# Mamba and expert block on one core: the drive rows in PSUM, the C product and the softplus product on GpSimd, the third convolution on TensorE

**Trace summary.** One profiled execution on the slowest core, in us unless ns is written; L12 is line 12 of the kernel. 1 busy time (PEld: TensorE's weight loads), 2 busy tenths in 40 slices (PEclk: granted clock), 3 DMA queues, 4 the chain that ended last, 5 costly groups with the idle time before them and its releaser, 6 DMA issues. The chain is left out here.

```text
span 1222.9 us, 18513 instructions
## 1 busy us (share of the span) xinstructions
PE 1014.3 (83%) x6422; PEld 915.5 (75%) x6422; DVE 1021.6 (84%) x1024; ACT 779.6 (64%) x2092; POOL 565.0 (46%) x192
## 2 busy tenths in 40 slices
PE   3978779898897979788897798965899449999997
PEld 2856668777776867787786787855788339999996
DVE  2668999999999999999999999899975665665563
ACT  0377998798869869787977986875461103333332
POOL 1003555455445454545545545444542056666664
PEclk8967899999988999999899899887888659999999
DMA  8240332223322223222233222330341912223232
GB/s 196 62 158 1 108 123 77 76 83 108 116 79 76 77 84 137 88 76 79 77 99 131 76 77 76 104 117 31 128 127 31 290 36 41 40 39 42 43 40 26
DMA packets 40454, 106.21 MB, mean 87 GB/s; under 512 B 10413, under 2 KB 27583, under 8 KB 32190
## 3 DMA queue, kind: packets, MB, share of 16 engines
q1 hardware_dynamic: 30718, 95.60, 24.3%
q0 software_dynamic: 9520, 9.61, 5.5%
q10 hardware_dynamic: 144, 0.07, 0.0%
HBM read 96.01 MB, written 8.44 MB: 85 GB/s over the span
## 5 line engine op out<-in xcount | busy, mean ns | idle before, releaser
L1417 POOL TENSOR_TENSOR work<-work 128x1974 f32<-128x1974 f32 x96 | 417.6, 4351 | 511.4 <-DVE work L1110 511.4
L502 ACT ACTIVATE work<-acts,negA 128x140 f32<-128x140 f32 x1536 | 474.0, 399 | 31.9 <-DVE work L1103 31.7
L1103 DVE TENSOR_TENSOR_SCAN work<-work,px 128x2256 f32<-128x2256 f32 x96 | 465.2, 4846 | 13.9 <-ACT work L502 11.7
L764 PE MATMUL px<-work,ident 128*128 128x141 f32 x2672 | 372.2, 300 | 6.1 <-POOL work L1417 6.0
L764 PEld LDWEIGHTS px<-work,ident 128*128 128x128 f32 x2672 | 364.2, 206 | 8.5 <-POOL work L1417 8.0
L1090 DVE TENSOR_TENSOR px<-acts,work 128x2256 f32<-128x2256 f32 x96 | 241.0, 2511 | 2.9
L677 PE MATMUL pg<-xT,work 96*128 (+1 forms) x360 | 105.8, 441 | 25.8 <-ACT acts L459 14.7
L1401 POOL DMA_INDIRECT out<-acts,xp_w x43 | 88.5, 2058 | 75.4 <-DMA out<-acts,xp_w 65.1
L677 PEld LDWEIGHTS pg<-xT,work 96*128 96x128 f32 x360 | 70.7, 206 | 46.9 <-issue 30.8
L757 PE MATMUL px<-acts,diagD 128*128 128x141 f32 x192 | 49.0, 341 | 68.0 <-DVE acts L1128 68.0
L631 ACT ACTIVATE acts<-pg,acts 128x128 f32<-128x128 f32 x132 | 38.9, 365 | 103.1 <-PE pg L954 103.1
(11 more groups left out here) (165 smaller groups left out, 1097.0 us busy)
## 6 DMA issues: line engine op xcount, KB each, us to landing
work<-bc_rows SPq DMA_DIRECT2D x64, 1128.0 KB, 8.4
work<-in_W2b SPq DMA_DIRECT2D x8, 579.0 KB, 10.3
work<-in_W1T SPq DMA_DIRECT2D x8, 576.0 KB, 9.7
work<-in_patches SPq DMA_DIRECT2D x1, 2304.0 KB, 23.2
out<-h SPq DMA_DIRECT2D x1, 1440.0 KB
normalised<-acts SPq DMA_DIRECT2D x2, 480.0 KB
work<-in_patches SPq DMA_DIRECT2D x1, 768.0 KB, 8.0
work<-in_b SPq DMA_DIRECT2D x8, 96.0 KB, 11.0
```

The costliest lines, as they stand in the source:

```text
L502: last = nc.scalar.activation(rows[:, n, t0:t1], delta[:, s, m, b * L + t0:b * L + t1], ACT.Exp, scale=negA[:, d, m, n:n + 1])
L764: end = nc.tensor.matmul(dst, ident[:, :], X[:, k % 3, n * L:(n + 1) * L], start=False, stop=(n == cm - 1), skip_group_check=True)
L1103: nc.vector.tensor_tensor_scan(x, dec, add, 0.0, ALU.mult, ALU.add).then_inc(scan_d, 1)
L1417: nc.gpsimd.tensor_tensor(x, x, bc[:, b % 2, 1, 0:o], ALU.mult).then_inc(hc_pool, 1)
```

**Old kernel.**

| what | value |
| --- | --- |
| time, median of 3 runs | 1223.33 us (1221.7 to 1230.63) |
| the profiled execution | 1224.97 us |
| its span in the trace | 1222.9 us |
| GpSimd's C products, first to last start | 98.9 to 933.1 us |
| VectorE busy, 574 to 680 us | 104.67 of 106 us |
| TensorE busy, 574 to 680 us | 92.32 of 106 us |
| ScalarE busy, 574 to 680 us | 89.00 of 106 us |
| GpSimd busy, 574 to 680 us | 55.05 of 106 us |
| VectorE's waits, 90 to 940 us | for TensorE's sums 19.4 + 2.2 us, for ScalarE's decays 11.7 us |

**Reference program.**

```python
def _mamba(x, in_w, conv_w, conv_b, xproj_w, dt_w, dt_b, Alog, Dskip, out_w):
    u, z = jnp.split(jnp.einsum('bld,ed->ble', x, in_w), 2, axis=-1)
    u = silu(causal depthwise conv of u over 4 steps, + conv_b)
    dt, Bm, Cm = jnp.split(jnp.einsum('bld,ed->ble', u, xproj_w), [DT_RANK, DT_RANK + D_STATE], axis=-1)
    delta = softplus(einsum('blr,dr->bld', dt, dt_w) + dt_b)
    A = -jnp.exp(Alog)
    dA = jnp.exp(jnp.einsum('bld,dn->bldn', delta, A))
    dBu = jnp.einsum('bld,bln,bld->bldn', delta, Bm, u)
    # per step: h = dA_t * h + dBu_t;  y = einsum('bdn,bn->bd', h, C_t)
    y = (ys + u * Dskip) * silu(z)
    return jnp.einsum('bld,od->blo', y, out_w)

h = concat(layernorm(patch projection of x), txt)        # 16 sequences of 64 + 77 rows, 192 wide
h = h + forward mamba(layernorm(h)) + mamba on the reversed sequence, reversed back
h = h + top-2-of-8 expert feed-forward(layernorm(h))
```

**Patch.**

- The drive multiply no longer reads du from SBUF. Before every second one VectorE copies the du rows of the next two steps (2 x 141 elements) to a free part of a PSUM bank, and the multiply reads them there.
- GpSimd multiplies all 16 states by C, directly after the scan; VectorE does none of it, but for 10 states of the very last step.
- The softplus product (du = delta * u) moves from VectorE to GpSimd, ahead of its C product of step 9. VectorE's softplus addition moves from step 9 to step 8. ScalarE's side of the softplus (its logarithm stands after the decays of step 9) stays where it is.
- The third block of the convolution goes to TensorE like the other two, at step 3; its output is copied by ScalarE at step 4, and its diagonal weights are made by ScalarE at step 2. VectorE's three taps and ScalarE's first tap go away.
- The two parts of the output projection move one step later on TensorE (from steps 3 and 4 to step 4 and the head of step 5), and VectorE's first addition of its result from step 3 to step 4.

```diff
@@ -37,13 +37,13 @@
 RANK = D // 16
 XP = RANK + 2 * NS
 GB = 4
-CM = 14
+CM = NS
 CM_LAST = 6
 GT = GB * L
 HG = GT // 2
 NG = BATCH // GB
 GTILES = GT // TP
-CP = 2
+CP = MD
 KI = GB * MD
 CW = NS * L
 PADL = L + 6
...
@@ -189,6 +189,7 @@
         pg = ctx.enter_context(nc.psum_tensor("pg", [128, 2, 512], F32))
         inc = px[:, 0:5, :].rearrange("p a n -> p (a n)")[:, 0:CW]
         py = px[:, 5, 0:MD * L]
+        drive = px[:, 4, CW - 4 * 512:CW - 4 * 512 + 2 * L].rearrange("p (s t) -> p s t", s=2)
         pair = (pg, px[:, 4:6, :])
 
         scratch = nc.dram_tensor("bc_rows", (2 * NG, GB, 2 * NS, L), F32, kind="Internal").ap()
...
@@ -264,6 +264,10 @@
             return CM_LAST if last and k == KI - 1 else CM
 
 
+        def place(k):
+
+            return k % 2 if k // 2 % 3 != 1 else 1 - k % 2
+
         def of_batch(x, b):
 
             return x[:, :, b * L:(b + 1) * L]
...
@@ -310,8 +314,6 @@
             def load_chunk(g, d, b):
                 it, s = 2 * g + d, b % 2
                 need(sp, dbu_d, KI * it + MD * (b - 2) + MD)
-                apart(sp)
-                need(sp, hc_vec, KI * it + MD * (b - 2) + MD)
                 apart(sp)
                 need(sp, hc_pool, KI * it + MD * (b - 2) + MD)
                 apart(sp)
...
@@ -415,39 +416,26 @@
             def copy_u(it, m, src=pg):
 
                 act.wait_ge(u_mm, MD * it + m + 1)
-                if m < CP:
-                    need(act, conv_mm, CP * (it - 1) + m + 1)
-                else:
-                    need(act, conv_d, it)
+                need(act, conv_mm, CP * (it - 1) + m + 1)
                 nc.scalar.activation(upad[:, m, :, 3:3 + L].rearrange("p (a b) t -> p a b t", a=2),
                                      src[:, :, 0:HG].rearrange("p a (b t) -> p a b t", b=2), ACT.Copy).then_inc(u_cp, 1)
 
-            def first_tap(it, s, d):
-
-                m, o = CP, 0 if d == 0 else 6
+            def conv_taps(it, d, m):
+
+                need(act, conv_mm, CP * it + m // 2)
+                for k in range(4):
+                    last = nc.scalar.activation(diag_conv[:, m % 2, k, :], ident[:, :], ACT.Copy, scale=conv_w[:, d, m, k:k + 1])
+                last.then_inc(taps_rdy, 1)
+
+            def copy_conv(it, s, d, m, src=pg):
+
+                act.wait_ge(conv_mm, CP * it + m + 1)
                 need(act, du_d, it - 1)
-                need(act, dA_rdy, KI * (it - 1))
-                act.wait_ge(u_cp, MD * (it + 1))
-                nc.scalar.activation(delta[:, s, m, :].rearrange("p (b t) -> p b t", b=GB), upad[:, m, :, o:o + L], ACT.Identity,
-                                     bias=chan[:, d, 0, m:m + 1], scale=conv_w[:, d, m, 0:1]).then_inc(tap_act, 1)
-
-            def conv_taps(it, d):
-
-                need(act, conv_mm, CP * it)
-                for m in range(CP):
-                    for k in range(4):
-                        last = nc.scalar.activation(diag_conv[:, m, k, :], ident[:, :], ACT.Copy, scale=conv_w[:, d, m, k:k + 1])
-                last.then_inc(taps_rdy, 1)
-
-            def copy_conv(it, s, d, m, src=pg):
-
-                act.wait_ge(conv_mm, CP * it + m + 1)
                 nc.scalar.activation(halves(delta[:, s, m, :]), src[:, :, 0:HG], ACT.Identity, bias=chan[:, d, 0, m:m + 1]).then_inc(c_cp, 1)
 
             def silu_u(it, s):
 
                 act.wait_ge(c_cp, CP * (it + 1))
-                act.wait_ge(conv_d, it + 1)
                 need(act, op_mm, 2 * (it - 1))
                 nc.scalar.activation(us[:, s], delta[:, s], ACT.Silu).then_inc(us_rdy, 1)
 
...
@@ -507,15 +495,16 @@
 
                 if k == 0:
                     copy_u(it + 1, 0)
-                    conv_taps(it + 1, e)
+                    conv_taps(it + 1, e, 0)
+                    conv_taps(it + 1, e, 1)
                 if k == 1:
                     copy_u(it + 1, 1)
                     copy_u(it + 1, 2)
-                    first_tap(it + 1, e, e)
                 if k == 2:
                     copy_conv(it + 1, e, e, 0)
-                if k == 3:
-                    copy_conv(it + 1, e, e, 1)
+                    conv_taps(it + 1, e, 2)
+                if k in (3, 4):
+                    copy_conv(it + 1, e, e, k - 2)
 
             def late_steps(it, k, e):
 
...
@@ -697,17 +688,17 @@
 
             def conv(it, d, m, dst=pg):
 
+                pe.wait_ge(taps_rdy, CP * it + m + 1)
                 if m == 0:
-                    pe.wait_ge(taps_rdy, it + 1)
                     pe.wait_ge(u_cp, MD * it + (2 if begins(it) else 3))
-                elif begins(it):
+                elif m == 1 and begins(it):
                     pe.wait_ge(u_cp, 3)
                 else:
-                    pe.wait_ge(c_cp, CP * it + m)
+                    pe.wait_ge(c_cp, CP * it + (m - 1 if begins(it) else m))
                 for half in range(2):
                     for k in range(4):
                         o = k if d == 0 else 6 - k
-                        last = nc.tensor.matmul(dst[:, half, 0:HG], diag_conv[:, m, k, :],
+                        last = nc.tensor.matmul(dst[:, half, 0:HG], diag_conv[:, m % 2, k, :],
                                                 upad[:, m, 2 * half:2 * half + 2, o:o + L], start=(k == 0), stop=(k == 3))
                 last.then_inc(conv_mm, 1)
 
...
@@ -756,7 +747,8 @@
                     need(pe, y_part, GB * it + b)
                 nc.tensor.matmul(dst, diagD[:, d, m, :], us[:, d, m, b * L:(b + 1) * L],
                                  start=(m == 0), stop=False, skip_group_check=True)
-                pe.wait_ge(hc_vec, KI * it + k + 1)
+                if cm < NS:
+                    pe.wait_ge(hc_vec, 1)
                 for n in range(cm, NS):
                     nc.tensor.matmul(dst, ident[:, :], X[:, k % 3, n * L:(n + 1) * L], start=False, stop=False, skip_group_check=True)
                 pe.wait_ge(hc_pool, KI * it + k + 1)
...
@@ -812,12 +804,12 @@
                     proj_u(*n, 1)
                 if k == 1 and late:
                     proj_u(*n, 2)
-                if k in (1, 2) and late:
+                if k in (1, 2, 3) and late:
                     conv(it + 1, e, k - 1)
-                if prev and k == 3 and late:
+                if prev and k == 4 and late:
                     pe.wait_ge(c_cp, CP * (it + 2))
                     out_proj(it - 1, e, 0)
-                if prev and k == 4 and late:
+                if prev and k == 5 and not late:
                     pe.wait_ge(h_add, 2 * it - 1)
                     out_proj(it - 1, e, 1)
 
...
@@ -1059,18 +1051,6 @@
             last.then_inc(diag_rdy, 1)
 
 
-            def conv(it, s, d):
-
-                m = CP
-                dve.wait_ge(tap_act, it + 1)
-                dst = delta[:, s, m, :].rearrange("p (b t) -> p b t", b=GB)
-                for k in range(1, 4):
-                    o = k if d == 0 else 6 - k
-                    if k > 1:
-                        dve.wait_ge(tap_d, 2 * it + k - 1)
-                    nc.vector.scalar_tensor_tensor(dst, upad[:, m, :, o:o + L], conv_w[:, d, m, k:k + 1], dst, ALU.mult, ALU.add)\
-                        .then_inc(conv_d if k == 3 else tap_d, 1)
-
             by_state = lambda x: x.rearrange("p (n t) -> p n t", n=NS)
 
             def zero_column(it, d, k):
...
@@ -1079,15 +1059,22 @@
                 need(dve, scan_d, KI * it + k - 1)
                 nc.vector.memset(by_state(dA[:, k, :])[:, :, t0:t0 + 1], 0.0).then_inc(zero_col, 1)
 
-            def mult_b(it, s, k):
-
-                b, m = k // MD, k % MD
+            def copy_drive(it, s, k):
+
                 if k == 0:
                     dve.wait_ge(du_d, it + 1)
+                need(dve, dbu_d, KI * it + k)
+                x0, x1 = sorted(GB * (i % MD) + i // MD for i in (k, k + 1))
+                nc.vector.tensor_copy(drive, du[:, s].rearrange("p m (b t) -> p (m b) t", b=GB)[:, x0:x1 + 1:x1 - x0, :]).then_inc(drive_cp, 1)
+
+            def mult_b(it, s, k):
+
+                b, m = k // MD, k % MD
+                dve.wait_ge(drive_cp, KI // 2 * it + k // 2 + 1)
                 if m == 0:
                     dve.wait_ge(bc_ld[b % 2], 64 * it + 32 * (b // 2) + 32)
                 need(dve, scan_d, KI * it + k)
-                nc.vector.tensor_tensor(by_state(inc), du[:, s, m, b * L:(b + 1) * L].unsqueeze(1).to_broadcast([128, NS, L]),
+                nc.vector.tensor_tensor(by_state(inc), drive[:, place(k), :].unsqueeze(1).to_broadcast([128, NS, L]),
                                         by_state(bc[:, b % 2, 0, :]), ALU.mult).then_inc(dbu_d, 1)
 
             def scan(it, d, k):
...
@@ -1113,12 +1100,6 @@
 
                 dve.wait_ge(sp_rdy, it + 1)
                 nc.vector.scalar_tensor_tensor(delta[:, s], du[:, s], 0.0, delta[:, s], ALU.max, ALU.add).then_inc(delta_d, 1)
-
-            def softplus_mult(it, s):
-
-                dve.wait_ge(delta_d, it + 1)
-                dve.wait_ge(us_rdy, it + 1)
```

(84 more changed lines are left out.)

**Predicted.** VectorE was taken to bound the eight iterations: 30 us gained over seven, about 33 us of logarithm waits, other waits cancelling and a few us given back at head and ends made about 1221 us, range 1202 to 1244 us.

**Effect.** Run time went up by 1.9%.

The changed kernel takes 1249.72 us (median of 4 runs, 1246.32 to 1252.5) beside 1225.54 us for the kernel before in the same set of runs. The ratio is 1.0193 with a 95% interval of 1.0145 to 1.0242, so the change makes the kernel slower by about 2%. That lies above the predicted range.

The account below looks back on a forecast made before the run.

Parts of the forecast that it names:

- the early addition and its price: Softplus addition after scan 8: VectorE waits 4.5 to 5 us per iteration for ScalarE's logarithm, about 33 us.
- room on GpSimd: GpSimd's C product fills 5.0 us of a 7.7 us step, plus 3.8 us for the softplus product once an iteration.
- no hindrance of the drive multiply: GpSimd's C product overlaps the drive multiply, which has one operand in PSUM; neither was expected to slow the other.
- the step that set a gain of about the same size, and more, against this wait: Net 4.3 us per iteration off VectorE, 30 us over seven, plus a few us elsewhere, against about 33 us of waiting.
- The other waits would cancel: VectorE's other waits: perhaps 2 us more at step 4 for the output projection, about as much less from earlier GpSimd products.
- The head, the last iteration and the rest would give back 5 us: Outside the seven iterations: iterations without a successor, the head and shorter steps give back a few us.
- The first iteration would come out about even: Iteration 0: 4.7 us of waiting set against 4.3 us gained on VectorE.
- The C product's removal: Twelve C products leave VectorE per iteration, about 0.2 us gained each, as their 0.44 us overlap their neighbours.
- The softplus addition kept at 1.9 us: VectorE's softplus addition, moved to after scan 8, was taken to last 1.9 us still.
- The removal of the three taps: Three convolution taps leave VectorE in each iteration, a gain of 3 x 0.80 us.
- The named way to the slower side: Drive multiply takes 0.3 us longer beside GpSimd, 96 times: 29 us, ending near 1250 us; slower by over 1% had 0.30.

**Why the prediction was wrong.**

**The main cause of the slowdown is the softplus addition, moved one step ahead of ScalarE's logarithm that it needs.** VectorE, the bounding engine, stands 4.4 us for it in each of seven iterations, 30.8 us in all. With this addition put back after scan 9, and the softplus product on GpSimd one step later, the changed kernel takes 1216.66 us and is 0.7% faster than before (ratio 0.993, 0.9902 to 0.9958). The same early addition as the only edit to the kernel before takes it to 1254.01 us, 2.3% slower (1.0191 to 1.027), with 32.2 us of this wait. So the loss goes when the early addition is taken out of the changed kernel, and comes when it alone is put into the kernel before.

**What held: the early addition and its price.** The prediction saw that the logarithm stays behind the decays of step 9, read from the trace of before that it ends 4.8 us after scan 8, and foresaw 33 us of waiting, where 30.8 us came. The chain from the output projection's addition after scan 5 to the logarithm, which it took as 30 us, is 28.4 to 31.7 us long before and 28.4 to 30.3 us after (iterations 1 to 6).

**What held: room on GpSimd, and no hindrance of the drive multiply.** The multiply takes 2513 ns beside GpSimd against 2511 ns alone. With du read from SBUF instead, the multiply or GpSimd's product takes 7.3 us, whichever starts second, and the kernel takes 1421 us. The Trainium skill, SBUF — State Buffer, section "Who interferes with whom", says that a VectorE instruction with two inputs in SBUF contends with a GpSimd instruction that reads SBUF, that the lock is exclusive, and that the order of issue decides who blocks; these two lengths agree with each of the three.

**What failed: the step that set a gain of about the same size, and more, against this wait.** The prediction reached 1221 us by setting 30 us of work taken off VectorE, "a few us" from the head and the ends of the loop (5 us, by its sum), and other waits that cancel, against the 33 us. All that the change does besides the early addition is worth 9.9 us (1226.51 - 1216.66), not some 35. These terms of the sum missed; the sizes are from the profiled executions:

- *The other waits would cancel.* It expected 2 us of wait per iteration for the later output projection, and as much back from other waits. In iterations 1 to 6 the wait came nearly as foreseen, 10.9 us in six times, and part of it came back: VectorE's waits for ScalarE's decays and for TensorE's sums fell there from 13.8 to 7.5 us. But in iteration 0, where no output projection stands, the same waits grew from 5.3 to 12.0 us. Over all eight iterations they went from 33.3 us (19.4 + 11.7 + 2.2) to 34.6 us (18.7 + 14.2 + 1.7), so that nothing was left to set against the 10.9 us. With these 1.3 us this is the largest miss, some 12 us. An earlier product on GpSimd couldn't give back much: from 150 to 880 us TensorE waited for it 4.5 us in five times before, and 1.8 us once after. What lengthened the waits in iteration 0 stays open.
- *The head, the last iteration and the rest would give back 5 us.* The first scan starts 4.4 us later (95.35 against 90.99), as the third convolution now passes through TensorE and ScalarE in the head: with the convolution and the output projection in their old places it starts at 91.2 us, and with only the softplus addition and product put back still at 94.5 us. The last iteration took 0.9 us more and the rest 1.2 us less. In all 4 us were lost instead.
- *The first iteration would come out about even* (4.7 us of waiting against 4.3 us gained), and grew by 8.3 us. Of that 6.7 us are the waits named above. With the addition put back it grew by 0.8 us. But only 4.8 us of the 7.5 us between these two kernels stand in steps 8 and 9, at the addition; the other 2.7 us stand in steps 2 and 7, ahead of the first instruction in which the two programs differ, and are a difference between two executions.
- *The C product's removal.* It was put at 0.2 us per step and gave 0.09 (a bare step went from 7.67 to 7.58 us). The 0.44 us of the C product lay mostly beside the end of the multiply: the scan began 0.27 us (median) after the multiply's end with it, and 0.11 us without. A copy to PSUM was put at 0.4 us and cost 0.27 (a bare step with one takes 7.85 us). Per iteration the two give a loss of 0.5 us (6 x 0.27 - 12 x 0.09) instead of nothing, 3.8 us in seven.
- *The softplus addition kept at 1.9 us.* It takes 2.43 us in the mean, because at step 8 it starts while GpSimd is still at its C product; both inputs of both instructions are in SBUF. In the kernel before with the addition alone moved ahead, where GpSimd is idle at that time, it keeps 1.92 us. After scan 9, where it starts just ahead of GpSimd, it takes 1.895 us and GpSimd waits. That is 3.7 us over seven iterations.

The waits (12 us), the head and the ends (4 us lost and 5 us not gained), the copies and C products (3.8 us) and the stretched addition (3.7 us), less the 2.2 us by which the wait for the logarithm stayed below 33 us, make some 27 us of the 28.7 us between 1221 and 1249.72 us. This is a rough sum, as each term is read from one execution.

The removal of the three taps came out as foreseen: step 2 shrank by 2.5 us. The move of the convolution to TensorE isn't the loss. With the convolution and the output projection back in their old places, and all else as changed, the kernel takes 1260.74 us, 11 us more than the changed one. In its iterations the wait for the output projection is gone, but the taps have two inputs in SBUF and now stand beside GpSimd's longer and earlier product, at 1580 ns each instead of 804. So the change of GpSimd's share and the removal of VectorE's taps belong together. The lengthened taps account for 16 us (3 x 0.78 us in seven iterations); without them that kernel would take some 1244 us, an estimate, which is still 18 us above the kernel before, as VectorE still waits 29.8 us for the logarithm.

**The named way to the slower side wasn't the one that happened.** It was hindrance of the drive multiply by GpSimd, near 1250 us. The measured time is that figure, by chance: the multiply wasn't slowed, and the time came from a wait that the prediction had priced and then netted away.

**What to carry to other kernels.**

A wait that is read off the trace with its length, on the engine that bounds, is a firm term (here 33 us foreseen and 30.8 us measured); gains set against it are to be priced each from the start-to-start distance of the bounding engine's instructions, not from the busy time of what is removed, and "other waits will shrink" is worth nothing until the chain behind each of them is named. When a consumer is moved a step ahead, look where the producer stands in its own engine's fixed order: here moving the addition without the logarithm cost 2.3%; moving both wasn't tried. When work goes to GpSimd, look for every VectorE instruction with two operands in SBUF that will run beside it: one input in PSUM freed both engines for the drive multiply. Where that isn't possible, let the VectorE instruction start first, if GpSimd has time to spare: its product then took 6.6 us instead of 5.0 when the softplus addition stood ahead of it.

**What the runs showed of the hardware.**

VectorE and GpSimd, with all their inputs in SBUF, do not slow each other in part but run one after the other: 7.33 us for a multiply of 2.51 us that starts 0.03 us after GpSimd's product of 4.98 us, and 7.28 us for the product when the multiply starts 0.04 us ahead of it. With du in PSUM the same multiply takes 2.51 us beside the same product. The convolution's taps (804 ns alone) show the same: three of them that began 2.51 us before the end of GpSimd's product (442.14 and 444.65 us) took 4.80 us, which is these 2.51 and about three times their own length. The copy of 282 elements to PSUM takes 0.44 us, yet costs 0.27 us between two scans.

GpSimd's product of 2256 elements takes 4.98 us where VectorE's takes 2.51 us, a factor of 1.98. The Trainium skill, GPSIMD Engine Reference, section "Engine selection", has elementwise work with two inputs about twice as slow on GpSimd, and these two numbers agree.
